# Order of the last two rows of layer one and the first steps of layer two in a two-layer graph kernel

## The chip, the cores and the metric

The kernel runs on one core of one Trainium2 chip. The metric is the time of one execution on the device, in microseconds (us). A core has five engines with queues of their own: PE (matrix products, with PEld for its weight loads), DVE, ACT and POOL for elementwise work, and SP, which here issues all DMAs. Each queue is worked in order, and engines wait for one another on semaphores.

## The reference

Two graph layers over 4096 nodes with 256 features, each with a residual and a layer norm behind it:

```
deg = max(count of nonzeros in each row of adj, 1)
layer one:  x = layernorm(x + relu((a_norm @ x + x) @ W + b)),   a_norm = dinv * (adj + I) * dinv
layer two:  h = x @ W_sa;  scores[i, j] = s_left[i] + s_right[j]
            e = where(adj != 0, exp(-leaky_relu(scores)), 0);  x_a = (e / row sum of e) @ h
            x_b = adj @ (x @ W_gcnb) + b_gcnb
            x = layernorm(x + sigmoid(gate_a * x_a + gate_b * x_b))
```

The gates are sigmoids of products of `adj @ x` and `x` with small vectors. The adjacency is symmetric and holds zeros and ones.

## The kernel before

**Layer one** goes over the rows in 32 tiles of 128 rows (`NT` = 32; m is the number of a tile in the order of work). For a tile PE turns packed words of the adjacency and sums over all nodes with 64 matmuls (`sum_unit`, L1284; four units of 16, each adding one to `s_mm`), into PSUM bank m % 2. DVE takes the sum two tiles later, in four parts: `combined` (L936 reads the bank, then L940 adds the residual; result in the row buffer `u`), `moments` (L946, L949), `normed` (L966 normalises `u`; L970 and L972 make the shift and the high part of the row for memory, `x1p`; L975 makes the low part; between them the first two of four dot products of the row, L955) and the last two dots. POOL makes the scale out of the moments (`norm_scale`, L558 and L560) and, once the low part is there (`s_x1`), sets one column of the row (`fix`, L585 and L588, adding to `s_fix`). SP then writes the row to memory (`tile_out`, which waits for `s_fix`).

**Layer two** goes over eight blocks of 512 nodes, in 32 steps a block. In step n of block 0:

- ACT makes `af`, the mask of the step (L768), and an exponential in PSUM, `e1x` (L772). In block 0 there is one buffer for `e1x`, so the exponential of step n waits for `em` of step n - 1. Behind the exponential of step n ACT rounds the last step's result: `ehi` of step n - 1 (L781).
- DVE makes the masked step, `em` = min(`e1x`, `qsr`) * `af` (L1040; `step`).
- POOL makes the low part, `elo` = `em` - `ehi` (L612; `low`).
- PE runs four matmuls with `af` (`step_A`, L1379 and L1380), four with `ehi` (L1395 and L1396) and, behind a wait for `s_elo`, two with `elo` (L1399; `step_E`). In step 0 it waits, ahead of the second half of the `ehi` matmuls, for `s_pl` of the last tile's L936, since these go to the bank that this sum sits in.

**The passage.** ACT may write the first mask once two units of the last tile's sum are done (the masks lie where these units' features lay). In DVE's queue stand, in this order: two small tables (L1031); `combined`, `moments`, `normed` and the two last dots of tile 30 (the last but one); steps 0 and 1; `combined` of tile 31; steps 2 to 4; `moments` of 31; steps 5 to 7; `normed` of 31; steps 8 and 9; its last two dots; and so on. POOL runs `norm_scale` and `fix` of tile 30, then the low parts. All rows of layer one and the masked steps of block 0 use the same engines, and `u` is one buffer: `combined` of a tile waits until all dots of the tile before are done (`s_dots`).

The order of the queue was:

```python
combined(NT - 2, a)
moments(NT - 2, a)
normed(NT - 2, a)
dot(NT - 2, a, 2)
dot(NT - 2, a, 3)
dve.wait_ge(s_tabe, len(EARLY))
step(0, 0, True)
step(1, 1, True)
combined(NT - 1, b)
for k in range(2, NT):
    step(k, k, True)
```

Of the kernel before, what the change touches and what calls it, by code (L numbers as in the profile page):

```python
# [5 lines left out]
ALU = mybir.AluOpType  # L6
ACT = mybir.ActivationFunctionType
F32 = mybir.dt.float32
# [3 lines left out]
P = 128  # L12
# [19 lines left out]
ONES = P  # L32
SHIFT = 1.0 / 15.0
FOLD = -1.0 / 240.0
TILE0 = 8
# [7 lines left out]
def two_layer_graph_kernel(nc, x, adj, W0, b0, Wsa, asa, Wg, bg, Wa, ba, Wb, bb, out):  # L43
    N, D = x.shape
    NT = N // P
# [15 lines left out]
    with ExitStack() as ctx:  # L61
# [15 lines left out]
        def keep(name, shape, dt):  # L77
            return sb(name, shape, dt)[0]
# [14 lines left out]
        stats = keep("stats", [P, 2, 6], F32)  # L93
# [8 lines left out]
        den_sb, shift = row_sb[:, 0:2], row_sb[:, 2:4]  # L102
        xones = keep("xones", [P, NT], F32)
        b0B = keep("b0B", [P, D], F32)
        VB = keep("VB", [P, 4, D], F32)
# [11 lines left out]
        assert at <= a_adjw + NG * CHUNK * mybir.dt.size(F32)  # L117
        xres = keep("xres", [P, 4, D], F32)
        pre = keep("pre", [P, 2, D], F32)
        u = keep("u", [P, D], F32)  # L120
        x1p = keep("x1p", [P, 2, 2 * D], F32R)


# [100 lines left out]
        s_c0 = sem("s_c0")  # L224
# [79 lines left out]
        def after(eng, semaphore, value):  # L304

            if not isinstance(value, int) or value > 0:
                eng.wait_ge(semaphore, value)
# [33 lines left out]
        def there(m):  # L341

            return not isinstance(m, int) or 0 <= m < NT
# [185 lines left out]
        def _(pool):  # L529
# [25 lines left out]
            def norm_scale(i, seen, value, done, count):  # L555

                pool.wait_ge(seen, value)
                pool.tensor_tensor(vare[:, i:i + 1], mv[:, i, 1:2], consts[:, 2:3], ALU.add).then_inc(done, 1)  # L558
                pool.wait_ge(done, 2 * count + 1)
                pool.tensor_tensor(rstd[:, i:i + 1], vare[:, i:i + 1], consts[:, 0:1], ALU.pow).then_inc(done, 1)  # L560
# [30 lines left out]
            def tile(m, t):  # L591
                if there(m):
                    degrees(m, t)
                if there(m - 2):
                    norm_scale(t % 2, s_c0, TILE0 * (m - 2) + AGGR0, s_rstd0, m - 2)
                if there(m):
                    own_z(m, t)
                if there(m - 2):
                    fix(m - 2, t % 2)

            for m in range((SPILL + 1) * TPB):
# [19 lines left out]
            for k in range(NT):  # L621
                low(k, k)
                if k == 5:
                    norm_scale(1, s_c0, TILE0 * (NT - 1) + AGGR0, s_rstd0, NT - 1)
                if k == 9:
                    fix(NT - 1, 1)
                if k == 20:
                    pool.wait_ge(s_x1out[0], 16 * NT // 2)
                    pool.wait_ge(s_x1out[1], 16 * NT // 2)
                    pool.memset(fold[:, :, :], FOLD).then_inc(s_foldc, 1)  # L630
                    pool.wait_ge(s_foldc, 1)
                    pool.memset(fold[0:1, 1, :], 1.0 / 16.0).then_inc(s_foldc, 1)
                if k == 29:
                    pool.wait_ge(s_wsum, 2 * KC)
                    pool.memset(Wsa_sb[0:1, 1, 0:D], 0.0).then_inc(s_wd, 1)
                    pool.memset(Wg_sb[0:1, 1, :], 0.0).then_inc(s_wd, 1)
                    pool.memset(Wsa_sb[:, 0, D:DG], 0.0).then_inc(s_wd, 1)
                    pool.memset(Wsa_sb[:, 1, D + 1:DG], 0.0).then_inc(s_wd, 1)
                    pool.tensor_copy(Wsa_sb[:, 1, D:D + 1], ident[:, 0:1]).then_inc(s_wd, 1)
# [246 lines left out]
        def _(dve):  # L886
# [42 lines left out]

            def combined(m, t):  # L930

                c, ui, own, sums = m * TILE0, u[:, :], pre[:, t % 2, :], bank[t % 2]
                dve.wait_ge(s_mm, UNITS * m + UNITS)
                dve.wait_ge(s_pre, m + 1)
                after(dve, s_dots, m)
                dve.scalar_tensor_tensor(out=ui, in0=sums[:, 0:D], scalar=rdeg[:, t, 0:1], in1=own,  # L936
                                         op0=ALU.mult, op1=ALU.add).then_inc(s_pl, 2)
                dve.wait_ge(s_in[t], 4 * (m - t) + 16)
                dve.wait_ge(s_pl, 2 * m + 2)
                dve.scalar_tensor_tensor(out=ui, in0=ui, scalar=0.0, in1=xres[:, t, :],  # L940
                                         op0=ALU.max, op1=ALU.add).then_inc(s_c0, 1)

            def moments(m, t):
                i, c = t % 2, m * TILE0
                dve.wait_ge(s_c0, c + 1)
                dve.bn_stats(stats[:, i, :], u[:, :]).then_inc(s_c0, 1)  # L946
                dve.wait_ge(s_c0, c + 2)
                past(dve)
                dve.bn_aggr(mv[:, i, :], stats[:, i, :]).then_inc(s_c0, 1)  # L949

            def dot(m, t, v):

                if v >= 2:
                    dve.wait_ge(s_c0, m * TILE0 + 4 + v)
                dve.scalar_tensor_tensor(  # L955
                    out=junk[:, v % 2, :], in0=u[:, :], scalar=1.0, in1=VB[:, v, :],
                    op0=ALU.mult, op1=ALU.mult,
                    accum_out=dots[:, v:v + 1, bass.ds(tile_of(m), 1)].rearrange("p a b -> p (a b)"))\
                    .then_inc(s_c0 if v < 3 else s_dots, 1)

            def normed(m, t):

                i, c = t % 2, m * TILE0
                ui = u[:, :]
                dve.wait_ge(s_rstd0, 2 * m + 2)
                dve.tensor_scalar(ui, ui, mv[:, i, 0:1], rstd[:, i:i + 1], ALU.subtract, ALU.mult)\  # L966
                    .then_inc(s_c0, 1)
                after(dve, s_x1out[i], 8 * (m - i))
                dve.wait_ge(s_c0, c + 4)
                dve.tensor_scalar(shift[:, i:i + 1], u[:, ONES:ONES + 1], SHIFT, None, ALU.mult).then_inc(s_shift, 1)  # L970
                dve.wait_ge(s_shift, m + 1)
                dve.tensor_scalar(x1p[:, i, 0:D], ui, shift[:, i:i + 1], None, ALU.add).then_inc(s_c0, 1)  # L972
                dot(m, t, 0)
                dve.wait_ge(s_c0, c + 5)
                dve.scalar_tensor_tensor(out=x1p[:, i, D:2 * D], in0=ui, scalar=shift[:, i:i + 1],  # L975
                                         in1=x1p[:, i, 0:D].bitcast(F32), op0=ALU.add, op1=ALU.subtract)\
                    .then_inc(s_x1, 1)
                dot(m, t, 1)

            def tile(m, slot, t):  # L980

# [52 lines left out]
            def step(n, k, first=False):  # L1034

                col = group_of(k // PACK) * PACK + k % PACK
                dve.wait_ge(s_e1, n + 1)
                dve.wait_ge(s_af, n + 1)
                after(dve, s_elo, n - EM_SLOTS + 1)
                dve.scalar_tensor_tensor(out=em[:, k % EM_SLOTS, :], in0=e1x[0 if first else k % 2][:, :],  # L1040
                                         scalar=qsr[:, col:col + 1], in1=af[:, k % AF_SLOTS, :].bitcast(F32),
                                         op0=ALU.min, op1=ALU.mult).then_inc(s_em, 1)
# [85 lines left out]
            a, b = (NT - 2) % TPB, (NT - 1) % TPB  # L1128
            combined(NT - 2, a)
            moments(NT - 2, a)  # L1130
            normed(NT - 2, a)
            dot(NT - 2, a, 2)
            dot(NT - 2, a, 3)
            dve.wait_ge(s_tabe, len(EARLY))
            step(0, 0, True)
            step(1, 1, True)
            combined(NT - 1, b)
            for k in range(2, NT):
                step(k, k, True)
                if k == 4:  # L1140
                    moments(NT - 1, b)
                if k == 7:
                    normed(NT - 1, b)
                if k == 9:
                    dot(NT - 1, b, 2)
                    dot(NT - 1, b, 3)
                if k == 28:
                    for f, (whole, n) in enumerate(((Wsa_sb, D), (Wg_sb, DG))):
                        dve.wait_ge(s_fold, f + 1)
                        for c in range(KC):  # L1150
                            dve.tensor_tensor(whole[:, c, 0:n], fold_ps[f], whole[:, c, 0:n], ALU.add)\
                                .then_inc(s_wsum, 1)
                if k == LATE_STEP:
                    dve.wait_ge(s_dots, NT)
                    tables(*LATE)
                    for a in range(2):
                        dve.tensor_scalar(gatex[:, :, a], dots[:, 2 + a, :], gbias[:, a:a + 1], None, ALU.add)\
                            .then_inc(s_tab, 1)
                if k == LATE_STEP + 4:
                    dve.wait_ge(s_tabe, len(EARLY) + 2)  # L1160
                    dve.tensor_scalar(epsrow[:, :], esl[:, :], EPS_SUM, None, ALU.mult).then_inc(s_tab, 1)
# [86 lines left out]
            t = TPB - 1  # L1248
# [258 lines left out]
```

## Time and profile before

| | us |
|---|---|
| median of 3 runs | 963.02 (961.89 to 963.09) |
| the profiled execution, whole | 956.34 |
| its span, first to last instruction | 954.5 |
| PE busy in the span | 944.2 (99%) |
| DVE, ACT, POOL busy | 691.5, 667.6, 571.0 |
| mean granted clock of PE | 0.997 |

The span is what the trace covers; the execution has 1.84 us around it. Times in the rows below are from the start of the span, and the passage from layer one to block 0 lies at 305 to 318 us. A busy share is an average over the whole; what a change in the passage is worth is read from the few microseconds where PE is not busy.

### The profile page before, as it was taken

How to read it: one execution, taken by the hardware profiler on the slowest of the kernel's cores; microseconds unless marked ns; L12 is line 12 of the kernel's file. 1: busy time of each engine (PE TensorE's matmuls, PEld its weight loads, DVE VectorE, ACT ScalarE, POOL GpSimd, SP SyncE). 2: the span in 40 equal slices, each digit the busy share in tenths (PEclk: the TensorE clock that was granted, in tenths of full speed). 3: DMA queues.
4: the chain of work that ended last, by engine and by line, in shares of the span. 5: the costliest groups of instructions: out<-in, count | busy, mean ns of one | idle time of the engine just before them, and what ended most of it. 6: DMA issues, size and time to landing. Idle time of an engine off the chain costs nothing.

```text
span 954.5 us, 19791 instructions
## 1 busy us (share of the span) xinstructions
PE 944.2 (99%) x5554; PEld 838.7 (88%) x5554; DVE 691.5 (72%) x1387; ACT 667.6 (70%) x1233; POOL 571.0 (60%) x767
## 2 busy tenths in 40 slices
PE   9999999999999999999999999999999999999996
PEld 9999999999999788888888888888888888888885
DVE  5788888889888743577577667757757766875774
ACT  6876566666562787867867877777787786677773
POOL 0366667767775665565565555656565665665665
PEclk9999999999999999999999999999999999999998
DMA  9899998888884245434363433333343342434322
GB/s 319 242 314 375 365 330 285 288 288 300 295 285 141 67 160 186 189 139 154 117 231 112 140 123 115 143 108 142 113 146 118 108 161 99 154 104 148 121 93 72
DMA packets 54060, 176.42 MB, mean 185 GB/s; under 512 B 6370, under 2 KB 20482, under 8 KB 45186
## 3 DMA queue, kind: packets, MB, share of 16 engines
q1 hardware_dynamic: 54018, 175.94, 53.6%
q8 instruction: 16, 0.26, 0.1%
q14 instruction: 26, 0.21, 0.1%
HBM read 159.12 MB, written 16.79 MB: 184 GB/s over the span
## 4 chain that ended last, share of the span: by engine, by line
PE 97%; DVE 2%; ACT 0%; issue 0%; POOL 0%; POOLq 0%; DVEq 0%; ACTq 0%
PE bank L1284 25%; PE bank L1395 12%; PE bank L1399 12%; PE bank L1396 12%; PE bank L1380 12%; PE bank L1379 12%; PE bank L1413 4%; PE bank L1272 3%; PE bank L1326 2%; PE bank L1311 1%; PE bank L1258 0%; PE bank L1452 0%; DVE st L1224 0%; DVE w L1215 0%; PE bank L1429 0%
## 5 line engine op out<-in xcount | busy, mean ns | idle before, releaser
L612 POOL TENSOR_TENSOR elo<-em,ehi 128x512 fp32r<-128x512 f32 x256 | 338.6, 1323 | 249.4 <-ACT ehi L781 249.4
L1040 DVE SCALAR_TENSOR_TENSOR em<-bank,qsr,af 128x512 f32<-128x512 f32 x256 | 191.1, 749 | 180.6 <-ACT bank L772 175.8
L1284 PE MATMUL bank<-X,af 128*128 128x256 f32 x2048 | 253.1, 284 | 0.0
L1284 PEld LDWEIGHTS bank<-X,af 128*128 128x128 f32 x2048 | 247.4, 192 | 0.0
L768 ACT ACTIVATE af<-adjw 128x512 fp32r (+1 forms) x256 | 161.3, 630 | 100.3 <-PE bank L1380 89.6
L1395 PE MATMUL bank<-ehi,xs 128*128 128x512 f32 x512 | 199.5, 390 | 1.1 <-ACT ehi L781 1.1
L1379 PE MATMUL bank<-af,xs 128*128 128x512 f32 x512 | 199.8, 390 | 0.0
L1380 PE MATMUL bank<-af,xs 128*128 128x512 f32 x512 | 199.5, 390 | 0.0
L1396 PE MATMUL bank<-ehi,xs 128*128 128x512 f32 x512 | 199.4, 389 | 0.0
L772 ACT ACTIVATE bank<-slB,nsr 128x512 f32 (+1 forms) x256 | 173.1, 676 | 5.8 <-DVE em L1040 5.8
L781 ACT CAST ehi<-em 128x512 fp32r<-128x512 f32 x256 | 155.3, 607 | 6.7 <-DVE em L1040 6.7
L1399 PE MATMUL bank<-elo,xs 128*128 128x512 f32 x512 | 157.7, 389 | 0.0
L681 ACT ACTIVATE rowb<-raw 128x1024 uint8<-128x1024 f32 x128 | 134.7, 1055 | 21.4 <-DMA raw<-in_adj_dram 14.9
L1395 PEld LDWEIGHTS bank<-ehi,xs 128*128 128x128 f32 x512 | 96.1, 188 | 22.0 <-ACT ehi L781 1.6
L1399 PEld LDWEIGHTS bank<-elo,xs 128*128 128x128 f32 x512 | 96.0, 188 | 20.5 <-POOL elo L612 0.4
L1396 PEld LDWEIGHTS bank<-ehi,xs 128*128 128x128 f32 x512 | 96.1, 188 | 20.3
L1379 PEld LDWEIGHTS bank<-af,xs 128*128 128x128 f32 x512 | 96.1, 188 | 19.9 <-DVE otA_lo L1050 1.1
L1380 PEld LDWEIGHTS bank<-af,xs 128*128 128x128 f32 x512 | 96.1, 188 | 18.5
L924 DVE TENSOR_SCALAR af<-adjw 128x1024 fp32r (+1 forms) x128 | 89.4, 698 | 22.7 <-PE bank L1284 16.8
L687 ACT COPY adjw<-bank 128x512 f32<-128x512 f32 (+1 forms) x64 | 37.0, 580 | 74.5 <-PE bank L1272 74.5
L955 DVE SCALAR_TENSOR_TENSOR bank<-u,VB 128x256 f32<-128x256 f32 x128 | 54.5, 445 | 0.0
L560 POOL TENSOR_TENSOR rstd<-vare,consts 128x1 f32<-128x1 f32 x60 | 44.1, 735 | 4.7
(145 smaller groups left out, 1061.9 us busy)
## 6 DMA issues: line engine op xcount, KB each, us to landing
raw<-in_adj_dram SPq DMA_DIRECT2D x128, 512.0 KB, 5.5
xs<-x_parts SPq DMA_DIRECT2D x64, 1024.0 KB, 4.9
x_parts<-x1p SPq DMA_DIRECT2D x32, 256.0 KB, 5.6
xe<-x_parts SPq DMA_DIRECT2D x32, 256.0 KB, 3.9
xres<-in_x_dram SPq DMA_DIRECT2D x32, 128.0 KB, 5.4
adj_spill<-adjw SPq DMA_DIRECT2D x2, 2048.0 KB, 10.6
adjw<-adj_spill SPq DMA_DIRECT2D x2, 2048.0 KB, 9.3
X_in<-in_x_dram SPq DMA_DIRECT2D x7, 512.0 KB, 10.0
```

The lines of the kernel that those rows point to most:

```text
L612: pool.tensor_tensor(elo[:, k % EH_SLOTS, :], em[:, k % EM_SLOTS, :], ehi[:, k % EH_SLOTS, :].bitcast(F32), ALU.subtract).then_inc(s_elo, 1)
L681: act.activation(rowb[:, t % 2, q * QUARTER:(q + 1) * QUARTER], raw[:, q, :], ACT.Copy, bias=ZERO, accum_out=degq[:, t % 2, q:q + 1]).then ...
L768: act.activation(af[:, k % AF_SLOTS, :], chunk, ACT.Copy, bias=-ZERO).then_inc(s_af, 1)
L772: act.activation(e1x[0 if first else k % 2][:, :], sl, ACT.Exp, bias=nsr[:, T * PACK + b:T * PACK + b + 1], scale=SLOPE - 1.0).then_inc(s_ ...
L781: act.copy(ehi[:, (k - 1) % EH_SLOTS, :], em[:, (k - 1) % EM_SLOTS, :]).then_inc(s_ehi, 1)
L1040: dve.scalar_tensor_tensor(out=em[:, k % EM_SLOTS, :], in0=e1x[0 if first else k % 2][:, :], scalar=qsr[:, col:col + 1], in1=af[:, k % AF_ ...
L1284: ins = pe.matmul(bank[i][:, 0:D], af0[:, unit, j * P:(j + 1) * P], X[:, unit * JU + j, part * D:(part + 1) * D], start=(unit == 0 and j = ...
L1379: pe.matmul(accA[c][:, :], hi[c], a, start=(k == 0), stop=False, skip_group_check=True)
L1380: ins = pe.matmul(accA[c][:, :], lo[c], a, start=False, stop=(k == NT - 1), skip_group_check=True)
L1395: pe.matmul(accE[c][:, :], hi[c], eh, start=(k == 0), stop=False, skip_group_check=True)
L1396: pe.matmul(accE[c][:, :], lo[c], eh, start=False, stop=False, skip_group_check=True)
L1399: ins = pe.matmul(accE[c][:, :], hi[c], el, start=False, stop=(k == NT - 1), skip_group_check=True)
```

## The change

`u` becomes two buffers, one for even and one for odd tiles, so that `combined` of a tile waits for the dots of the tile before the last one only. `normed` is cut in two: `row_and_high` (L966, L970, L972) and `low_and_dots` (first dot, L975, second dot). In the passage DVE's queue gets a new order: `combined` and `moments` of tile 30, step 0, `row_and_high` of 30, `combined` of 31, step 1, `low_and_dots` of 30, step 2, the last two dots of 30, step 3 and so on as before. On POOL, `fix` of tile 30 moves from ahead of the first low part to behind the third. The dots' waits on `s_c0` are raised by one where `combined` of 31 has added to it in between. The other tiles run the same instructions in the same order.

```diff
-        u = keep("u", [P, D], F32)
+        u = keep("u", [P, 2, D], F32)
...
-                if there(m - 2):
+                if there(m - 2) and not (isinstance(m, int) and m == NT):
                     fix(m - 2, t % 2)
...
+                if k == 2:
+                    fix(NT - 2, 0)
                 if k == 9:
                     fix(NT - 1, 1)
...
             def combined(m, t):
 
-                c, ui, own, sums = m * TILE0, u[:, :], pre[:, t % 2, :], bank[t % 2]
+                c, ui, own, sums = m * TILE0, u[:, t % 2, :], pre[:, t % 2, :], bank[t % 2]
                 dve.wait_ge(s_mm, UNITS * m + UNITS)
                 dve.wait_ge(s_pre, m + 1)
-                after(dve, s_dots, m)
+                after(dve, s_dots, m - 1)
...
-            def dot(m, t, v):
+            def dot(m, t, v, more=0):
 
                 if v >= 2:
-                    dve.wait_ge(s_c0, m * TILE0 + 4 + v)
+                    dve.wait_ge(s_c0, m * TILE0 + 4 + v + more)
...
+            def normed(m, t):
+                row_and_high(m, t)
+                low_and_dots(m, t)
...
             combined(NT - 2, a)
             moments(NT - 2, a)
-            normed(NT - 2, a)
-            dot(NT - 2, a, 2)
-            dot(NT - 2, a, 3)
             dve.wait_ge(s_tabe, len(EARLY))
             step(0, 0, True)
+            row_and_high(NT - 2, a)
+            combined(NT - 1, b)
             step(1, 1, True)
-            combined(NT - 1, b)
+            low_and_dots(NT - 2, a)
             for k in range(2, NT):
                 step(k, k, True)
+                if k == 2:
+                    dot(NT - 2, a, 2, 1)
+                    dot(NT - 2, a, 3, 1)
```

## Rows read from the trace of the kernel before

**Rows 1.** The page: its first part, and the chain that ended last, by engine

```profile
PE 944.2 (99%) x5554; PEld 838.7 (88%) x5554; DVE 691.5 (72%) x1387; ACT 667.6 (70%) x1233; POOL 571.0 (60%) x767
...
PE 97%; DVE 2%; ACT 0%; issue 0%; POOL 0%; POOLq 0%; DVEq 0%; ACTq 0%
```

**Rows 2.** Waits of PE from 300 us on: total us, times, longest us

```profile
PE bank L1395 <- ACT ehi L781: 1.1, 1, 1.1
```

**Rows 3.** Table by stretch: us, each engine's busy time, PE's clock, DMA

```profile
311.50:313.70 2.20, 1.08 (x7) 0.56 (x5) 1.44 (x4) 1.30 (x3) 0.00 (x0) 1.00 0.00 0
```

**Rows 4.** Chain of waits, 300 to 345 us: start us, us, what

```profile
311.24 0.52 DVE bank L955 x3
```

**Rows 5.** Timeline, PE: start us, us, engine, line, operation, out<-in

```profile
296.04 15.60 PE L1284 MATMUL bank<-X,af 128*128 128x256 f32 x128
...
311.47 0.40 PE L1379 MATMUL bank<-af,xs 128*128 128x512 f32 x1
...
313.69 0.50 PE L1395 MATMUL bank<-ehi,xs 128*128 128x512 f32 x1 [1.12 <-ACT ehi L781]
...
315.06 0.74 PE L1399 MATMUL bank<-elo,xs 128*128 128x512 f32 x2
...
315.64 0.40 PE L1379 MATMUL bank<-af,xs 128*128 128x512 f32 x1
...
317.48 0.62 PE L1399 MATMUL bank<-elo,xs 128*128 128x512 f32 x2
...
317.93 0.39 PE L1379 MATMUL bank<-af,xs 128*128 128x512 f32 x1
...
333.34 0.62 PE L1399 MATMUL bank<-elo,xs 128*128 128x512 f32 x2
```

**Rows 6.** Timeline, DVE, in the passage and at step 9

```profile
300.27 0.69 DVE L924 TENSOR_SCALAR af<-adjw 128x1024 fp32r x1 [0.55 <-PE bank L1284]
...
306.06 0.47 DVE L936 SCALAR_TENSOR_TENSOR u<-bank,rdeg,pre 128x256 f32<-128x256 f32 x1
306.64 0.42 DVE L940 SCALAR_TENSOR_TENSOR u<-u,xres 128x256 f32<-128x256 f32 x1
...
308.80 0.41 DVE L966 TENSOR_SCALAR u<-u,mv,rstd 128x256 f32<-128x256 f32 x1 [0.94 <-POOL rstd L560]
...
309.77 0.43 DVE L955 SCALAR_TENSOR_TENSOR bank<-u,VB 128x256 f32<-128x256 f32 x1
...
311.62 0.74 DVE L1040 SCALAR_TENSOR_TENSOR em<-bank,qsr,af 128x512 f32<-128x512 f32 x1
313.13 0.75 DVE L1040 SCALAR_TENSOR_TENSOR em<-bank,qsr,af 128x512 f32<-128x512 f32 x1 [0.76 <-ACT bank L772]
...
316.71 0.75 DVE L1040 SCALAR_TENSOR_TENSOR em<-bank,qsr,af 128x512 f32<-128x512 f32 x1 [0.76 <-ACT bank L772]
...
330.23 1.50 DVE L955 SCALAR_TENSOR_TENSOR bank<-u,VB 128x256 f32<-128x256 f32 x1
```

**Rows 7.** Timeline, ACT, in the passage

```profile
308.46 0.68 ACT L772 ACTIVATE bank<-slB,nsr 128x512 f32<-128x512 f32 x1
...
312.40 0.69 ACT L772 ACTIVATE bank<-slB,nsr 128x512 f32<-128x512 f32 x1 [2.72 <-DVE em L1040]
313.03 0.60 ACT L781 CAST ehi<-em 128x512 fp32r<-128x512 f32 x1
```

**Rows 8.** Timeline, POOL: end of a fix, low parts of steps 0, 8, 9

```profile
311.06 0.30 POOL L588 TENSOR_TENSOR x1p<-consts 128x2 fp32r<-128x2 f32 x1
313.71 1.30 POOL L612 TENSOR_TENSOR elo<-em,ehi 128x512 fp32r<-128x512 f32 x1 [2.35 <-ACT ehi L781]
...
330.15 1.29 POOL L612 TENSOR_TENSOR elo<-em,ehi 128x512 fp32r<-128x512 f32 x1 [3.25 <-ACT ehi L781]
331.80 1.45 POOL L612 TENSOR_TENSOR elo<-em,ehi 128x512 fp32r<-128x512 f32 x1 [0.36 <-ACT ehi L781]
```

**Rows 9.** Timeline, SP: the first DMA behind the passage

```profile
322.72 0.34 SPq L438 DMA_DIRECT2D xs<-x_parts  x1
```

More of the change, by code:

```diff
@@ L945, in moments @@
                 dve.wait_ge(s_c0, c + 1)
-                dve.bn_stats(stats[:, i, :], u[:, :]).then_inc(s_c0, 1)
+                dve.bn_stats(stats[:, i, :], u[:, i, :]).then_inc(s_c0, 1)
                 dve.wait_ge(s_c0, c + 2)
@@ L949, in moments @@
                 dve.bn_aggr(mv[:, i, :], stats[:, i, :]).then_inc(s_c0, 1)
-            def dot(m, t, v):
+            def dot(m, t, v, more=0):
                 if v >= 2:
-                    dve.wait_ge(s_c0, m * TILE0 + 4 + v)
+                    dve.wait_ge(s_c0, m * TILE0 + 4 + v + more)
                 dve.scalar_tensor_tensor(
-                    out=junk[:, v % 2, :], in0=u[:, :], scalar=1.0, in1=VB[:, v, :],
+                    out=junk[:, v % 2, :], in0=u[:, t % 2, :], scalar=1.0, in1=VB[:, v, :],
                     op0=ALU.mult, op1=ALU.mult,
@@ L959, in dot, with row_and_high @@
                     .then_inc(s_c0 if v < 3 else s_dots, 1)
-            def normed(m, t):
+            def row_and_high(m, t):
                 i, c = t % 2, m * TILE0
-                ui = u[:, :]
+                ui = u[:, i, :]
                 dve.wait_ge(s_rstd0, 2 * m + 2)
@@ L969, in normed, with low_and_dots @@
                 dve.wait_ge(s_c0, c + 4)
-                dve.tensor_scalar(shift[:, i:i + 1], u[:, ONES:ONES + 1], SHIFT, None, ALU.mult).then_inc(s_shift, 1)
+                dve.tensor_scalar(shift[:, i:i + 1], u[:, i, ONES:ONES + 1], SHIFT, None, ALU.mult).then_inc(s_shift, 1)
                 dve.wait_ge(s_shift, m + 1)
                 dve.tensor_scalar(x1p[:, i, 0:D], ui, shift[:, i:i + 1], None, ALU.add).then_inc(s_c0, 1)
+            def low_and_dots(m, t):
+                i, c = t % 2, m * TILE0
+                ui = u[:, i, :]
                 dot(m, t, 0)
```

## The prediction

> **What bounds the kernel now.** I read the page's first part and its chain first. PE is busy for 99% of the span and the chain that ended last is PE for 97% [rows 1], so a change on DVE, ACT and POOL is worth only what PE waits for them. The list of PE's own waits shows where that is: from the passage on there is one long wait, 1.1 us ahead of an `ehi` matmul [rows 2]. The table by stretch shows it as PE busy for 1.08 of 2.20 us, and that the granted clock stayed at 1.00 of 2.4 GHz through it [rows 3], so there is no lost clock to win back besides.
>
> The timeline of PE gives the whole price. Step 0 begins at 311.47 and step 1 at 315.64, so step 0 takes 4.17 us. A step that runs free takes 2.27 (the low-part matmuls of steps 1 and 8 stand at 317.48 and 333.34, seven steps apart) [rows 5]. So 1.90 us are lost in step 0, and no reordering of the passage can win more. They go to a row of waits that begins on DVE: the chain runs over the dots of tile 30 at 311.24 [rows 4], `em` of step 0 at 311.62 [rows 6], the exponential of step 1 at 312.40 and `ehi` of step 0 at 313.03 [rows 7], PE at 313.69 [rows 5], then the low part from 313.71 to 315.01 [rows 8] and PE's low matmuls at 315.06 [rows 5].
>
> **The change part by part.** I lay the new order on the old durations, with times on the old trace's clock.
>
> *Step 0 moves ahead.* Its exponential starts at 308.46 already; `em` came 0.73 after an exponential's start (312.40 to 313.13), so `em` of step 0 starts at 309.19 instead of 311.62 [rows 6, 7]. From `em` to `ehi` it was 1.41, to the low part 2.09, and that took 1.30 [rows 6 to 8]: `ehi` starts at 310.60, the low part runs from 311.28 to 312.58. PE asks for `ehi` after four matmuls, at 311.47 + 0.91 = 312.38, and for the low part at 313.29. Both are there. POOL can begin that low part, since `fix` of tile 30 no longer stands ahead of it; in the new order it would wait for DVE's later work.
>
> *The first rows of tile 30* follow: from L966 to the first dot it took 0.97 (308.80 to 309.77), so DVE is through at 309.19 + 0.74 + 0.97 = 310.90 [rows 6].
>
> *The added wait.* `combined` of tile 31 now stands ahead of step 1, and waits for the last sum. PE's sums start 0.1205 apart (128 from 296.04 to 311.47), so the last starts at 311.35 [rows 5]. DVE's notice: the 32nd of these matmuls started at 299.78, and L924, which waited for it, at 300.27, 0.49 later [rows 5, 6]. L936 so starts at 311.84, and DVE stands idle for 0.94. Behind it in DVE's queue is `em` of step 1, and behind that ACT's exponential of step 2, `ehi` of step 1 and its low part. L940 follows 0.58 later and takes 0.42 [rows 6]: done at 312.84. It reads two SBUF operands while POOL makes the low part of step 0; a dot that met one ended at 331.73, 0.29 behind it [rows 6, 8]. By that L940 would end at 312.58 + 0.29 = 312.87, so the hold costs nothing to speak of. I take 312.85. In PE's step 0 the second half of the `ehi` matmuls asks for L936 at 312.83; it is over at 311.84 + 0.47 = 312.31.
>
> *Step 1 is what is late next.* `em` of step 1 at 312.85 (before: 313.13), the exponential of step 2 0.78 later at 313.63, `ehi` of step 1 0.63 later at 314.26, its low part 0.68 later, from 314.94 to 316.24 [rows 6 to 8]. PE runs step 0 free and begins step 1 at 313.74. It would ask for this low part at 313.74 + 1.81 = 315.55, and gets it at 316.24 + 0.05 = 316.29; the short wait for `ehi` (ready at 314.86, asked for at 314.65) lies inside. Behind such a wait step 1 began 0.58 after the low matmuls (315.06 to 315.64) [rows 5]. So step 2 begins at 316.87. It began at 317.93 [rows 5]. **The sum: 1.06 us.** Of the 1.90 lost, 0.84 stays as a new wait for POOL in step 1.
>
> *The moved rest.* The low part and two dots of tile 30 now lie behind step 1. The five instructions from 309.77 to 311.62 took 0.37 each [rows 6]; three of them end `em` of step 2 up at 312.85 + 0.74 + 1.11 = 314.70. Its low part then runs from 314.70 + 2.09 = 316.79 to 318.09, for PE's ask at 316.87 + 1.81 = 318.68. It holds, with 0.6 to spare. The last two dots lie behind step 2, beside step 1's low part: the first is held to 316.53, the second ends near 316.9, and `em` of step 3 starts there, 0.2 behind its old 316.71 [rows 6]. Its low part ends 2.09 + 1.30 later at 320.29, for an ask at 320.95. `fix` of tile 30, two instructions of which the longer took 0.30 [rows 8], fits on POOL ahead of that. Were this cover gone, each 0.1 us more would come off the gain.
>
> *SP.* The write of row 30 waits for the moved `fix`, near 318.7. Ahead of it in SP's queue stands a load that was issued at 322.72 only, since it waits for PE's steps [rows 9]. Behind the write stand the next loads. So nothing queued there moves later. The two row buffers cost nothing: DVE is in order, and no `combined` of layer one has a wait on dots that were still running.
>
> *Further on,* `normed` and the last dots of tile 31 lie where they were, between steps 7 and 10. The low part of step 8 ended at 331.44 and PE asked for it at 333.34, 1.90 later [rows 5, 8]. With PE 1.06 earlier and DVE up to 0.2 later, 0.6 is left. All later waits are on work that PE itself paces, so the 1.06 should reach the end.
>
> **A rule that speaks against it.** A dot that met a low part took 1.50 against 0.43, and a low part behind a dot took 1.45 against 1.29 to 1.30 [rows 6, 8]. The Trainium skill's "SBUF — State Buffer", section "Who interferes with whom", says that a DVE instruction with two SBUF inputs and a GpSimd instruction that reads SBUF share a port pair, and that whoever starts first has it for the whole instruction. By that rule the change moves L940, L975 and four dots from a stretch with little POOL work into one with low parts, and the sum stays at 1.06 where each DVE instruction starts first or POOL is idle, and goes to the third rival's where one loses.
>
> **The rivals.** *The whole gap:* 1.90 gained, 963.02 - 1.90 = 961.1. Step 1's low part would have to be there by 315.55, with `em` of step 1 at 312.16, ahead of the end of L940 that stands in front of it in the queue. The starts of POOL are rough in a profile, which leaves it a small chance.
>
> *Nothing gained:* the last dot of tile 30 loses against step 2's low part (316.79 to 318.09) and ends at 318.38. `em` of step 3 follows there, its low part ends 3.39 later at 321.77, and PE, which asks at 320.95, waits 0.82, some 0.2 more with the notice and the restart. That leaves 0.04: 963.0. Against it: the dot can start near 316.5, 0.3 ahead of the low part, and at step 9 POOL was the one that waited [rows 8]. That DVE's added wait for the last sum holds the queue as long as the dots did, so that the change doesn't do what it says, gives the same time.
>
> *Slower:* the same loss, and one more in `normed` of tile 31. `em` from step 3 on would be 318.4 - 316.71 = 1.7 late, so the low part of step 8 would end at 333.1; one more hold of a whole low part, 1.3, makes 334.4. The point from which it decides is 333.34, PE's old ask: 1.1 beyond it, and 0.1 for the restart, is a loss of 1.2, 964.2. It needs two lost starts.
>
> **How the numbers follow.** The profiled execution took 956.34, its span 954.5 with 1.84 around it; the change would make it 955.3. The median of the runs, 963.02, is 0.7% above it. The gain is a stretch of waiting of fixed length, so I take it off the median as it is: 963.02 - 1.06 = 961.96, say 962.0. Chances: forecast 0.72 (own range 961.5 to 962.5, from the 0.1 to 0.5 that its notices, holds and restart leave open), the whole gap 0.08, nothing gained 0.12, slower 0.08. The range reaches from the whole gap's to most of the slower case's time, 0.3 wider below for the scatter of the runs (961.89 to 963.09): 960.8 to 963.9. A measurement can tell about 0.2%, 1.93 us, from no change. That is more than the whole gap, so faster by that needs the larger gain or scatter on its side: 0.13. Slower by that needs more than the slower rival's price: 0.05. Within it: 0.82.
>
> **What would show it.** In the new trace: `em` of step 0 about 2.2 us before PE's first `af` matmul instead of just behind it; no wait of PE for `ehi` in step 0; DVE idle near 0.9 ahead of the last L936; a wait of PE for POOL of some 0.7 in step 1; step 2 of PE 5.4 us behind step 0 (it was 6.46). Wrong it would be if PE waits again in step 3 or step 8, if the last dot of tile 30 takes over 1 us, or if a wait shows behind block 0.

## The result, and the profile after

Six executions of the changed kernel took 955.9 to 958.77 us, median 958.09. Six of the kernel before, on the same chip, took 961.89 to 963.71, median 962.78. The ratio is 0.9946, with an interval of 0.9933 to 0.9959. The forecast was 962.0, in a range from 960.8 to 963.9: the gain was 4.7 us by the medians where 1.06 was forecast.

The page of the changed kernel (first part, and the chain by engine) beside [rows 1] shows PE bound as before. DVE's and POOL's busy times are a little longer; nothing in these lines tells of 4.7 us:

```profile
PE 945.0 (99%) x5554; PEld 838.1 (88%) x5554; DVE 694.4 (73%) x1387; ACT 668.2 (70%) x1233; POOL 579.5 (61%) x767
...
PE 95%; DVE 2%; DMA 1%; issue 1%; POOL 0%; ACT 0%; SPq 0%; DVEq 0%; POOLq 0%; ACTq 0%
```

The profiled execution took 958.77, which is *longer* than the profiled execution of before, 956.34. That was the first thing to explain: the medians say that the change gains, the two traces taken alone say that it loses. The timeline of PE through the passage, changed kernel (start, duration, then the idle time ahead of an instruction and what ended it), answers to [rows 5]:

```profile
309.65 4.09 PE L1297 MATMUL bank<-X,af 128*128 128x256 f32 x32 [0.84 <-DVE af L926]
313.58 0.40 PE L1392 MATMUL bank<-af,xs 128*128 128x512 f32 x1
...
314.82 0.50 PE L1408 MATMUL bank<-ehi,xs 128*128 128x512 f32 x1 [0.15 <-ACT ehi L783]
...
316.20 0.73 PE L1412 MATMUL bank<-elo,xs 128*128 128x512 f32 x2 [0.19 <-POOL elo L612]
316.77 0.39 PE L1392 MATMUL bank<-af,xs 128*128 128x512 f32 x1
...
318.41 0.50 PE L1408 MATMUL bank<-ehi,xs 128*128 128x512 f32 x1 [0.55 <-ACT ehi L783]
...
319.78 0.74 PE L1412 MATMUL bank<-elo,xs 128*128 128x512 f32 x2 [0.17 <-POOL elo L612]
320.36 0.40 PE L1392 MATMUL bank<-af,xs 128*128 128x512 f32 x1
```

Step 0 begins at 313.58 and step 2 at 320.36: 6.78, where 6.46 stood before and 5.40 was forecast. The span itself accounts for both numbers. Step 0 begins 2.11 later than before and the passage is 0.32 longer, together 2.43, and 958.77 - 956.34 is 2.43. So layer one ahead of the passage was slower here: PE's list of waits has 0.84 for DVE's last to-float unit (L926, the first row above) and 0.9 for its first `X_in` loads, and neither stands in the trace of before. And the passage began with a DVE that was late. DVE's timeline of the same stretch, beside [rows 6]:

```profile
310.84 0.23 DVE L1042 TENSOR_SCALAR nsr<-dots 128x16 f32<-128x16 f32 x2
310.99 0.47 DVE L938 SCALAR_TENSOR_TENSOR u<-bank,rdeg,pre 128x256 f32<-128x256 f32 x1
312.75 0.75 DVE L1051 SCALAR_TENSOR_TENSOR em<-bank,qsr,af 128x512 f32<-128x512 f32 x1
```

The sum of tile 30 (now L938) starts at 310.99. In the trace of before it started at 306.06 [rows 6], 4.9 earlier, though PE began this tile's sum only 0.83 earlier there (296.04 [rows 5], 296.87 here). The change does not touch what runs ahead of that. So the question became what makes DVE this late in some executions, and what each order of the passage costs then.

**Theory:** layer one runs in one of two rhythms, whatever the kernel. In the kept rhythm the passage loses 1.90 in the old order and the change wins 1.06 of it, as forecast. In the late rhythm DVE reaches the passage over 5 us behind PE, the old order costs far more, and the change wins 3.5 to 4.5. **Rivals:** the two row buffers and the loosened wait, which also act in layer one, win the time there; or one part of the change (the first step ahead) wins all of it.

### The profile page after: what moved, and what is told of

The parts are those of the page before. It is cut to its first block, busy times and chain, and to the rows that moved or that the text cites. A ratio compares the mean times of both kernels' runs of the same rounds, so it can differ in the third digit from the quotient of the medians.

```text
span 957.0 us, 19795 instructions
## 1 busy us (share of the span) xinstructions
PE 945.0 (99%) x5554; PEld 838.1 (88%) x5554; DVE 694.4 (73%) x1387; ACT 668.2 (70%) x1233; POOL 579.5 (61%) x767
## 4 chain that ended last, share of the span: by engine, by line
PE 95%; DVE 2%; DMA 1%; issue 1%; POOL 0%; ACT 0%; SPq 0%; DVEq 0%; POOLq 0%; ACTq 0%
PE bank L1297 24%; PE bank L1412 12%; PE bank L1393 12%; PE bank L1392 12%; PE bank L1409 12%; PE bank L1408 12%; PE bank L1426 4%; PE bank L1285 3%; PE bank L1339 2%; DMA X_in<-in_x_dram 1%; PE bank L1324 1%; DVE bank L957 0%; PE bank L1465 0%; DVE w L1228 0%; DVE st L1237 0%
## 5 line engine op out<-in xcount | busy, mean ns | idle before, releaser
L926 DVE TENSOR_SCALAR af<-adjw 128x1024 fp32r (+1 forms) x128 | 89.2, 697 | 7.1 <-ACT adjw L689 4.3
L830 ACT ACTIVATE w<-w 128x256 f32<-128x256 f32 x28 | 11.7, 419 | 47.1 <-DVE w L1103 47.1
```

## The experiments

### The kernel before, once more: its executions fall into two groups

Nothing is edited.

> The kernel before, unchanged, for a second trace. Theory (rhythm): the executions that were timed near 962.8 run layer one in another rhythm than the profiled one of 956.34: DVE waits for POOL's scale in each tile, its period is above PE's 8.55 us, so L936 of tile 30 comes over 5 us behind its sum (1.8 in the first trace), and PE's steps 0 to 2 of block 0 take 9 us or more (6.46 in the first trace). Time 962 to 963.5. Rival (time elsewhere): the trace shows the lag of 1.8 and the 6.46 again whatever the time, and the 6 us between the profiled and the timed executions lie in the start or in the later blocks.

It took 961.79. Beside it and the next three kernels the kernel before ran 25 times: 15 times in 956.3 to 958.2 (mean 956.96), 10 times in 961.4 to 962.8 (mean 962.07), never between. The six beside the prediction all lay in the upper group; the profiled execution of 956.34, from which every row ahead of the prediction comes, lay in the lower. This trace is one of the upper. DVE's waits between 40 and 300 us (total us, times, longest us) in the trace of before, which keeps the rhythm:

```profile
DVE af L924 <- PE bank L1284: 16.2, 32, 0.6
```

and in this one, of the same program:

```profile
DVE u L966 <- POOL rstd L560: 18.1, 29, 0.7
...
DVE af L924 <- PE bank L1284: 2.3, 9, 0.9
```

DVE waits for PE in the one and for POOL's scale in the other. The scale is two POOL instructions on 128x1 elements, `vare` (L558) and `rstd` (L560). POOL's and DVE's timelines near 197 us, trace of before:

```profile
197.23 0.19 POOL L558 TENSOR_TENSOR vare<-mv,consts 128x1 f32<-128x1 f32 x1 [1.34 <-DVE mv L949]
197.50 0.94 POOL L560 TENSOR_TENSOR rstd<-vare,consts 128x1 f32<-128x1 f32 x1
197.71 0.69 DVE L924 TENSOR_SCALAR af<-adjw 128x1024 fp32r x1 [0.55 <-PE bank L1284]
198.47 0.67 DVE L966 TENSOR_SCALAR u<-u,mv,rstd 128x256 f32<-128x256 f32 x1
```

and here, near 199:

```profile
199.45 0.69 DVE L924 TENSOR_SCALAR af<-adjw 128x1024 fp32r x1
199.48 0.71 POOL L558 TENSOR_TENSOR vare<-mv,consts 128x1 f32<-128x1 f32 x1 [1.30 <-DVE mv L949]
200.26 0.55 POOL L560 TENSOR_TENSOR rstd<-vare,consts 128x1 f32<-128x1 f32 x1
200.85 0.82 DVE L966 TENSOR_SCALAR u<-u,mv,rstd 128x256 f32<-128x256 f32 x1 [0.71 <-POOL rstd L560]
```

In the kept rhythm DVE is early: ahead of its to-float unit L924 it stands 0.55 for PE, `vare` falls into that gap and takes 0.19, and only `rstd` meets L924. In the late rhythm L924 starts at once, 0.03 ahead of `vare`, and `vare` takes 0.71 and ends within 0.05 of L924. Then the scale is late and L966 waits 0.71 for it.

How late DVE is can be counted from the end of PE's last matmul of a tile to the start of that tile's sum (the expectations count some 0.28 less). In the trace of before it is 1.83 to 1.96 for nearly all tiles and 2.10 at tile 30. Here it is 2.34 at tiles 3 to 8: L924 still waits 0.18 for PE, `vare` is free, and DVE waits 0.44 for `rstd`. From tile 9 on `vare` is held. PE's period is 8.55 us per tile, and from tile 10 to tile 30 DVE's is 8.72 on average, so it falls about 0.17 further behind with each tile, to 5.87 at tile 30. The gap in which `vare` would fit doesn't open again, so the rhythm holds itself. Why DVE's turn is that long from tile 10 on only isn't shown: at the tiles before, it was 8.55 with a held `vare` too (0.58 long, in the late kernel before below).

The Trainium skill's "SBUF — State Buffer", section "Who interferes with whom", says that DVE and GpSimd share a port pair, that `tensor_scalar` (as L924 is) is among the DVE instructions that can take it, and that the one that issues first has it for its whole length while the other is blocked. The trace agrees for `vare`: 0.71 beside L924 against 0.19 alone. It doesn't for `rstd`, which starts 0.21 ahead of L924 in the trace of before and still takes 0.94, until L924 is over, against 0.55 here; but POOL's starts are rough in a profile.

What the passage looks like behind a late DVE, PE's timeline of this trace:

```profile
309.20 4.10 PE L1284 MATMUL bank<-X,af 128*128 128x256 f32 x32 [0.69 <-DVE af L924]
313.13 0.40 PE L1379 MATMUL bank<-af,xs 128*128 128x512 f32 x1
...
318.17 0.74 PE L1395 MATMUL bank<-ehi,xs 128*128 128x512 f32 x1 [3.94 <-ACT ehi L781]
...
320.83 0.63 PE L1379 MATMUL bank<-af,xs 128*128 128x512 f32 x1
...
323.50 0.39 PE L1379 MATMUL bank<-af,xs 128*128 128x512 f32 x1
```

From step 0 to step 2 it is 10.37 instead of 6.46. The wait for the first `ehi` is 3.94 instead of 1.12, because `em` of step 0 stands behind the whole of tile 30's norm, row and dots:

```profile
316.10 0.75 DVE L1040 SCALAR_TENSOR_TENSOR em<-bank,qsr,af 128x512 f32<-128x512 f32 x1
```

And the clock falls, which it had not in [rows 3]. The table by stretch (us; busy time of PE, PEld, DVE, ACT, POOL; granted clock, DMA) over the same microseconds, this trace first and then the changed kernel's:

```profile
318.70:323.00 4.30, 4.30 (x14) 3.38 (x13) 2.15 (x5) 4.15 (x8) 3.30 (x3) 0.65 0.01 2
```

```profile
318.70:323.00 4.30, 4.13 (x18) 3.03 (x18) 3.44 (x8) 3.84 (x8) 3.33 (x5) 1.00 0.00 0
```

Behind the wait of 3.94 the granted clock is 0.65 on average, a mix of 1.2 and 2.4 GHz, and matmuls start 0.43 apart until 321.68, and 0.23 apart from there. Seven of them at 0.20 more are 1.4 us. So the late rhythm's price in the old order is 2.8 of wait and 1.4 of clock, less about 0.4 that PE waited for the low part of step 0 in the trace of before ([rows 5]: free at 313.69 + 4 x 0.23 = 314.61, started at 315.06) and doesn't here. That is 3.8 of the 3.91 between 10.37 and 6.46. The 0.69 that PE waits for DVE's last to-float unit (first row) comes ahead of step 0 and on top of this.

### Both orders in a layer one that can't fall late

Dots 2 and 3 of each tile but the last two run over 2 columns instead of 256, in both kernels, which gives DVE time to spare.

```diff
+ n = 2 if v >= 2 and not (isinstance(m, int) and m >= NT - 2) else D
- ... out=junk[:, v % 2, :], in0=u[:, :], in1=VB[:, v, :] ...
+ ... out=junk[:, v % 2, 0:n], in0=u[:, 0:n], in1=VB[:, v, 0:n] ...
```

> The kernel before with the last two dots of the tiles 0 to 29 made over 2 columns instead of 256 (they leave out most of two products that feed the gates), so that DVE has some 0.5 us less to do in each tile of layer one; tiles 30 and 31 are whole, and the passage is as it was. Rhythm: DVE keeps up with PE, the lag stays near 1.7, the time falls to 956 (955 to 957.5). Rival (time elsewhere): 962 to 963 as before.

> The changed kernel with the same two dots of tiles 0 to 29 made over 2 columns. Rhythm: DVE keeps up, and what the new order is worth is then what the forecast had from the first trace: 1.0 to 1.1 us less than the relieved kernel before, about 955. Rival (two buffers or the loosened wait save time in each tile): 4 to 5 us less than the relieved kernel before.

The old order took 955.96 (955.49 to 956.68, ratio to the kernel before 0.9978, 0.996 to 0.9995), the new one 955.68 (955.25 to 956.16, 0.996, 0.994 to 0.9979). The upper group is gone from both. The difference is 0.3 where 1.0 to 1.1 was expected. The first `af` matmuls of steps 0 and 2 in the old order (here and below, PE's timeline), and then in the new:

```profile
311.39 0.40 PE L1380 MATMUL bank<-af,xs 128*128 128x512 f32 x1
...
317.26 0.39 PE L1380 MATMUL bank<-af,xs 128*128 128x512 f32 x1
```

```profile
311.98 0.40 PE L1393 MATMUL bank<-af,xs 128*128 128x512 f32 x1
...
316.77 0.74 PE L1413 MATMUL bank<-elo,xs 128*128 128x512 f32 x2 [0.17 <-POOL elo L612]
317.36 0.40 PE L1393 MATMUL bank<-af,xs 128*128 128x512 f32 x1
```

The new passage is 5.38 long, as forecast (5.40). The old one is 5.87 here and not 6.46: a relieved DVE is only 1.3 to 1.4 behind PE (1.53 at tile 30, where it was 2.10), so its norm and dots of tile 30 end 0.6 earlier beside PE's step 0. So the pair differs by 0.5 in the passage; the other 0.2 of what the medians miss lies within the scatter of either kernel. What the old order costs depends on how late DVE is, even within the kept rhythm. The new order cost the same in this trace as in the forecast.

### Two row buffers and the loosened wait alone

```diff
-        u = keep("u", [P, D], F32)
+        u = keep("u", [P, 2, D], F32)
...
-                after(dve, s_dots, m)
+                after(dve, s_dots, m - 1)
```

> The kernel before with two row buffers and the wait for the dots loosened by one tile, in the old order. Rhythm: as before, ratio 0.998 to 1.002, since DVE works in order and never waited there. Rival (buffers): 0.995 to 0.997, most of the gain.

959.12, ratio 1.0006 (0.9982 to 1.0031), with both groups: four executions at 956.1 to 957.5, four at 961.6 to 962.7, and two at 959.1 of which there is no trace. In the traced one, which is late, step 0 to step 2 took 10.49:

```profile
313.47 0.40 PE L1379 MATMUL bank<-af,xs 128*128 128x512 f32 x1
...
323.96 0.39 PE L1379 MATMUL bank<-af,xs 128*128 128x512 f32 x1
```

No gain of the buffers by themselves shows, in the executions or in the passage; that rival falls.

### Both orders in a layer one that is always late

One DVE instruction on 128x1024 elements is put ahead of tile 3, and nothing else changes.

```diff
+            dve.tensor_scalar(esink[:, :], VB[...], 1.0, None, ALU.mult).then_inc(s_late, 1)
+            dve.wait_ge(s_late, 1)
             for m in range(3, (SPILL + 1) * TPB):
```

> The kernel before with one more DVE instruction of some 0.7 us (128x1024, into a buffer that nobody reads) between tiles 2 and 3 of layer one. Rhythm: the first trace sat at a lag of 1.55 to 1.68 us and stayed there, the second came to 2.07 and went on to 5.6; 0.7 more puts every execution beyond that, so all of them end at 961.5 to 963.5 and none near 957. Rival (what splits the executions lies elsewhere, in the load of the adjacency itself or behind layer one): the executions stay split between 957 and 962, each 0.7 later at most.

> The changed kernel with the same instruction at the same place. Rhythm: all executions at 957.5 to 959.5, 3.5 to 4.5 below the late kernel before, since with DVE late the old order's whole chain of tile 30 stands ahead of the first masked step. Rival (the change is worth the same 1.06 in either rhythm, and the rest of the 4.7 measured was the share of slow executions): 961 to 962, 1 below the late kernel before.

All ten executions of the old order lay in the upper group: 963.03 (961.85 to 963.74), ratio 1.0043 (1.0022 to 1.0064). All ten of the new order lay at 957.38 to 958.92, median 958.56. So one short delay at the start of layer one is enough to make every execution late, and the change is then worth 4.5, inside the 3.5 to 4.5 expected. PE in the old order (the passage is 11.35 long), and the granted clock behind its wait:

```profile
313.69 0.40 PE L1385 MATMUL bank<-af,xs 128*128 128x512 f32 x1
...
318.72 0.79 PE L1401 MATMUL bank<-ehi,xs 128*128 128x512 f32 x1 [3.93 <-ACT ehi L783]
...
325.04 0.39 PE L1385 MATMUL bank<-af,xs 128*128 128x512 f32 x1
```

```profile
318.70:323.00 4.30, 4.28 (x10) 3.37 (x11) 2.91 (x5) 4.15 (x8) 3.25 (x3) 0.50 0.00 2
```

Over the whole stretch the clock was at 1.2 GHz, the half of full speed, so this one lost even more than the trace above. In the new order steps 0 and 2 stand 6.75 apart, so the passage alone is 4.60 shorter, which accounts for all of the difference:

```profile
313.87 0.40 PE L1398 MATMUL bank<-af,xs 128*128 128x512 f32 x1
...
320.62 0.39 PE L1398 MATMUL bank<-af,xs 128*128 128x512 f32 x1
```

### The first step ahead, and nothing else

```diff
+            dve.wait_ge(s_tabe, len(EARLY))
+            step(0, 0, True)
             normed(NT - 2, a)
             dot(NT - 2, a, 2)
             dot(NT - 2, a, 3)
-            dve.wait_ge(s_tabe, len(EARLY))
-            step(0, 0, True)
             step(1, 1, True)
             combined(NT - 1, b)
```

> The kernel before with the first masked step alone moved, to right behind the moments of tile 30; one row buffer, the rest of tile 30 in one piece behind it, combined of 31 behind step 1, fix where it was. Laid on the slow trace of the changed kernel: em of step 1 at 316.6 instead of 316.35, so step 2 of PE at 320.6 instead of 320.4. Theory (the first step ahead of the rows is the part that pays): executions near 956 and near 958.6, as the changed kernel. Rival (the last sum ahead of step 1 and the low part behind pay): near 956.5 and 960.5 or more.

958.84 (ratio 0.9986, 0.9962 to 1.0009), in three bunches: 955.85 to 956.47, 958.2 to 959.1 and 960.3 to 961.0. The traced execution is one of the last:

```profile
313.36 0.40 PE L1379 MATMUL bank<-af,xs 128*128 128x512 f32 x1
...
317.52 0.80 PE L1395 MATMUL bank<-ehi,xs 128*128 128x512 f32 x1 [2.19 <-DVE u L936]
...
322.25 0.40 PE L1379 MATMUL bank<-af,xs 128*128 128x512 f32 x1
```

The lowest three executions (mean 956.24) lie 0.7 below the lower group of the kernel before beside them (956.92); no trace shows their passage. In the late one this part brings 10.4 down to 8.9 and no more: PE's next wait is 2.19 for the last sum, L936, which still stands behind step 1, the norm and four dots (it starts at 316.99; the full change has it at 314.71), and the clock falls behind that wait. The four executions near 958.6 are where the theory had all the late ones; without a trace of them it stays open what parts them from the three above 960. So the expectation that step 0 alone gives nearly all was wrong for the traced kind of late execution, and there the rest of the change, the last sum ahead of step 1 and the low part and dots behind, is worth another 2.1.

### Dots one tile later: can the rhythm be kept?

If DVE falls behind because it stands idle for a held scale, other work of DVE in that place should keep it on time. Dots 2 and 3 of a tile move to the next tile, between the moments and the second to-float unit (with a semaphore of their own, which the cut below leaves out).

```diff
                     moments(m - 2, e)
+                if there(m - 3):
+                    dot(m - 3, (t - 3) % TPB, 2, 3)
+                    dot(m - 3, (t - 3) % TPB, 3, 3)
                 to_float(m, slot, t, 1)
...
                 to_float(m, slot, t, 2)
-                if there(m - 2):
-                    dot(m - 2, e, 2)
-                    dot(m - 2, e, 3)
```

Of tile 29 the two dots stand behind step 0 in the first version, and right behind the moments of tile 30 in the second.

> The changed kernel with the last two dots of each tile moved one tile later, between the moments and the second to-float of the next tile, so that POOL has 0.75 us more for its scale before DVE asks for it. Theory (the slow rhythm is DVE waiting 0.71 in each tile for a scale that was held by the to-float): DVE's period falls under 8.55, all executions end at 955 to 956.5. Rival (the dots hold POOL as the to-float did, and the wait stays): split as the changed kernel, or slower, 958 to 960.

> As the kernel with the dots one tile later, but with the two dots of tile 29 in the passage right behind the moments of tile 30 instead of behind the first masked step, where they held the rows of tile 30 and, with them, the last sum up. DVE stood idle for 1.9 us there. Theory: steps 0 to 2 of PE fall from 6.15 to about 5.4 us, all executions at 955.4 to 956.2, none slow, about 0.7 below the version before it. Rival (the dots hold POOL's scale of tile 30, and the first step waits for the rows instead): no change, 956.6.

> The changed kernel, unchanged, for the two groups of its executions beside those of the kernel before on the same chip. Theory (rhythm): two groups, near 956.0 and near 958.5, against two of the kernel before near 956.9 and near 962.5; so the change is worth 0.8 to 1.1 in the fast rhythm and 3.6 to 4.4 in the slow. Rival (one price): both groups lower by the same.

The first version took 956.64 (956.31 to 957.9, ratio 0.9967, 0.9944 to 0.9991): no upper group, but the passage is 6.15 and most executions are above the 955 to 956.5 expected. Its DVE in the passage shows why:

```profile
309.98 0.75 DVE L1054 SCALAR_TENSOR_TENSOR em<-bank,qsr,af 128x512 f32<-128x512 f32 x1 [1.89 <-ACT bank L775]
...
312.07 1.45 DVE L977 TENSOR_SCALAR x1p<-u,row_sb 128x256 fp32r<-128x256 f32 x1
```

DVE stands idle for 1.89 ahead of `em` of step 0, with two dots behind it that could have run there; they then push L977 into POOL's low part, which holds it to 1.45 (0.35 at the same place in the changed kernel). The second version mends that: 955.96 (955.33 to 956.37, ratio 0.9961, 0.9941 to 0.9982), all twelve executions within 1.1 us. The changed kernel beside it took 957.93 (955.56 to 958.87), with four of twelve below 955.9 (mean 955.74), two at 957.14 and 957.51, and six at 958.35 to 958.87 (mean 958.68). The kernel before beside them has 10 executions at 956.87 on average and 13 at 962.64. So the change is worth 1.1 in the kept rhythm and 4.0 in the late one, where 0.8 to 1.1 and 3.6 to 4.4 were expected.

The traced execution of the changed kernel, 957.14, is one of the two in between, and shows a second way into the late rhythm. DVE is 1.84 behind PE up to tile 4; there L942 waits:

```profile
84.43 0.43 DVE L942 SCALAR_TENSOR_TENSOR u<-u,xres 128x256 f32<-128x256 f32 x1 [0.48 <-DVE u L938]
```

From tile 5 on DVE is 2.35 behind, from tile 13 on `vare` is held (0.71), and at tile 30 it is 5.47 behind. The passage is 6.78, as in the first trace of the changed kernel; step 0 begins 1.57 earlier (312.01), and 0.55 of that is a shorter wait for DVE's last to-float (0.29 instead of 0.84). So half a microsecond in the middle of layer one is enough as well. What held L942 there isn't shown: L938 had ended.

The second version of the dots is 2.0 below the changed kernel at the median, and since the changed kernel's own lower group is as low, it gains by keeping the rhythm. POOL's scale is held in it too (near 197 us `vare` takes 0.43 and `rstd` 0.90), but DVE has the two dots to do meanwhile. Its DVE waits between 40 and 300 us are for PE again:

```profile
DVE af L927 <- PE bank L1302: 16.8, 29, 0.9
...
DVE u L971 <- POOL rstd L561: 0.7, 1, 0.7
```

And its passage is the one that the prediction worked out, DVE first and then PE:

```profile
309.40 0.75 DVE L1054 SCALAR_TENSOR_TENSOR em<-bank,qsr,af 128x512 f32<-128x512 f32 x1 [1.13 <-ACT bank L775]
...
311.91 0.48 DVE L939 SCALAR_TENSOR_TENSOR u<-bank,rdeg,pre 128x256 f32<-128x256 f32 x1 [0.79 <-PE bank L1302]
...
312.99 0.74 DVE L1054 SCALAR_TENSOR_TENSOR em<-bank,qsr,af 128x512 f32<-128x512 f32 x1
```

```profile
311.64 0.40 PE L1397 MATMUL bank<-af,xs 128*128 128x512 f32 x1
...
316.42 0.74 PE L1417 MATMUL bank<-elo,xs 128*128 128x512 f32 x2 [0.17 <-POOL elo L613]
317.00 0.40 PE L1397 MATMUL bank<-af,xs 128*128 128x512 f32 x1
```

## Why the prediction was wrong

**The passage itself was right, for the rhythm that it was worked out in.** No trace has the changed kernel itself in the kept rhythm; the second version of the dots has the same steps in the passage, with two dots of tile 29 ahead of them where DVE was idle. In its trace step 2 begins 5.36 behind step 0; 5.40 was forecast. `em` of step 0 stands 2.24 ahead of PE's first `af` matmul (forecast 2.28: 309.19 for 311.47). PE does not wait for `ehi` in step 0. DVE stands idle for 0.79 ahead of the last sum (0.94), and that sum starts 0.27 behind step 0 (0.37). The new wait is where it was put, on POOL's low part of step 1: PE would be free for it at 311.64 + 2.27 + 1.81 = 315.72 and starts at 316.42, 0.70 later (forecast 0.74 from 315.55 to 316.29). The executions of the changed kernel itself say the same: 1.1 between the lower groups (955.74 and 956.87).

**The step that failed** is the one sentence that turned this into a time: "The gain is a stretch of waiting of fixed length, so I take it off the median as it is". The stretch has no fixed length. The profiled execution took 956.34 and the median was 963.02. The prediction named the 0.7% between them and asked nothing further of it. Those 6.7 us were the sign that the median belonged to executions with another passage: in them the stretch from step 0 to step 2 is 10.4 and not 6.46, so the old order loses there some 3.9 more than the term of 1.90 that the sum was taken from. With step 0 ahead and the last sum ahead of step 1 the same late DVE costs 6.78, so the change wins 3.6 of the passage in that rhythm, and 963.03 - 958.56 = 4.5 by the pair of kernels that are always late, where the old order also lost more to the clock. Which rhythm a median shows is chance: beside the next four kernels the median of the kernel before was 957.06, in the kept rhythm, where 1.06 would have been about right.

**Two bounds fell with it.** That "no reordering of the passage can win more" than 1.90 held for the trace that was read, and only there. And "there is no lost clock to win back" was right for [rows 3] and wrong for the executions that the median stands for.

**The rivals.** The whole gap did not occur: the wait for POOL in step 1 stands in the traces of the new order above. Nothing gained and slower did not either. The first of the last two dots of tile 30 is held by a low part (1.25 long at 318.76 in the changed kernel, against 0.42 to 0.43 alone), as the forecast had it; the last dot, on which "nothing gained" hung, took 0.46, and PE shows no wait behind step 1. By the prediction's own working one lost start leads to that rival, not to the third, which needs two. Each rival moved the passage's own queue; none asked whether the queue starts where the trace has it, and that was the larger size by far.

**The price of each part**, then, in the late rhythm: the row buffers nothing (10.49 against 10.37), step 0 ahead 1.5 (10.37 to 8.89), the last sum ahead of step 1 with the low part and dots behind 2.1 (8.89 to 6.78), each by one trace and with what the clock lost in it. In the kept rhythm three executions give 0.7 for step 0 ahead, against 1.1 for the whole change on another chip; no trace shows whether that differs.

**What stays open:** which event makes an execution late. In the two traces of the kernel before, the to-float unit of 50.50 (51.53 in the late one) waits for an adjacency tile that arrives later in the late one (`rowb` at 49.88 behind a wait of 1.52 for its DMA, against 48.84 and 0.78), and an added DVE instruction of some 0.7 is enough. It is not always this load: in the changed kernel's execution of 957.14 it was the 0.48 ahead of L942 at tile 4. Waits of PE for its first `X_in` loads (0.4 to 1.3 in all) move step 0, but are no mark of a late DVE: the execution of 957.14 has 0.8 of them, and DVE keeps time for four tiles behind them. Nor was it tried whether either order alters how often an execution is late: it was 4 of 6 and 8 of 12 for the new order, 6 of 6 and 13 of 23 for the old one beside it.

## What to carry to other kernels

Before a gain read from one trace is taken off a median, compare the profiled execution's time with the executions: 0.7% between them was more than this edit was worth in either rhythm, and it meant that another trace decided. Look in the loop ahead of the edit for an engine with little to spare per turn (here 0.55 of 8.55 us, and a delay of 0.5 used it up), and work the edit out a second time with that engine late. A queue order that puts what PE needs next first was worth most here with the engine late (4.0 to 4.5, against 1.1 on time and 0.3 with DVE relieved), so its price should be taken there too.

## What the hardware showed that was not expected

A POOL instruction on 128x1 elements, held by a DVE instruction beside it (0.71 instead of 0.19), goes with a loop that doesn't recover: a DVE that was 0.5 late at the start needs 8.72 per turn where PE needs 8.55, from tile 10 to tile 30. Executions of one program took 956.9 or 962.6, seldom anything between.

TensorE's granted clock stayed at 1.00 behind a wait of 1.12 [rows 3] and fell to half for a time behind waits of 3.94 and 3.93; behind a wait of 2.19 it was 0.66 on average in the stretch from 317.5 to 322. While it was down, the 512-column matmuls started 0.43 apart instead of 0.23. The Trainium skill's "TensorE: Matmul & The Clock Gate", Part 1, has a gate that passes fewer pulses after PE has been idle. The rows agree, with 1.4 us lost in one trace.
